# Router logits of a gated mixture-of-experts block: gate stationary in four column strips, one transpose a group

## The chip, the cores and the metric

One NeuronCore of a Trainium2 chip. The time is device microseconds of one execution, the median of the runs shown. The kernel before took 246.28 us (three runs, 246.27 to 246.29).

## The reference

A block of a vision-language model on 64 x 64 tokens of 128 features (4096 tokens): a gated attention-like step and then a gated mixture of experts with a shared expert.

```python
x = x + tanh(g_xattn) * xattn(layernorm(x), ctx)       # masked scores ctx.ctx^T of each sequence, applied to layernorm(x)
n = layernorm(x)
shared = silu(n @ sw1.T) @ sw2.T                       # hidden 512
gate_logits = n @ gate_w.T                             # 4096 tokens x 8 experts
top, idx = top_k(gate_logits, 2); gates = softmax(top)
x = x + tanh(g_ffn) * (shared + sum over the 2 chosen e of gates[e] * (silu(n @ w1[e].T) @ w2[e].T))
```

All values are fp32. What is changed is the line `gate_logits = n @ gate_w.T`.

## The kernel before

The 4096 tokens are 32 tiles of 128 tokens, in 8 groups (GROUPS) of G = 4 tiles. Each engine has its own instruction stream, written out by hand; semaphores order the streams. Two stages follow each other.

The routing stage runs `for s in range(GROUPS)` on each engine, in an order that works on several groups at once. For group s, TensorE (PE) transposes the normalised tokens n into `ps_n` (`transpose_n`, L962), ScalarE (ACT) copies them to `nT` (`evacuate_nT`, L557), PE makes the logits (`logits`, L971: stationary the transposed tokens of a tile, moving the 8 columns of the gate, one matmul a tile, each issued as two instructions since the data is fp32), and VectorE (DVE) runs `choose` (L708 to L733): the two largest logits, their indices, one-hot rows and a running count `so_far` (L726). PE then turns the counts into positions (`positions`, L980 and L981, which waits for `so_far`), and DVE's `place` (L743 on) turns these into row numbers, by which GpSimd (POOL) scatters the rows of n to DRAM (L485), with a memset of `spacer` (L491) between them.

In the same loop PE also makes the attention scores of a later group (`score(s + 3)`, L941 and L945), applies the scores of another (`apply_scores(s + 2)`, L955), and works through "units" of the shared expert (`shared_units`, L1001 up, L1009 down, handed out to the steps by `UNTIL`). ACT, in strict order, does `evacuate_nT`, then `centre_and_scale` (q, L542), `normalise` (n, L552) and `after_units` (sT, L566; the shared output, L569). DVE, besides `choose` and `place`, does `mask_scores` (L684), `residual` (L692, with the statistics behind it), `statistics1` (L649) and, in odd steps, `norms` (L669 to L676) ahead of `choose`.

PE's order in step s: in odd steps `apply_scores(s + 2)`; `transpose_n(s)`; `score(s + 3)` (in the last steps one shared unit); `logits(s)`; in step 0 `score(3)`; in even steps up to 4 `apply_scores(s + 2)`; `early` shared units (7 in odd steps up to 5, else 3); `positions(s)`; the remaining units.

At about 94 us the expert stage begins: PE transposes the gathered rows (L1063), multiplies them by the experts' weights (L1089 up, L1112 down), ACT applies silu (L611) and the gates (L617), POOL scatters the results (L512), and the groups are added up and stored.

Bank 2 holds `ps_n`; bank 3 holds `ps_logit`, `ps_pos` and two small counts. `logits(s)` may overwrite `ps_logit` once `pos_read` says that `place(s - 1)` has run.

Of the kernel before, what the change touches and what calls it, by code (L numbers as in the profile page):

```python
# [5 lines left out]
def flamingo_gated_moe(nc, xP, ctxT, g_both, sw1T, sw2T, w1T, w2T, gateT, outP):  # L6
# [9 lines left out]
    P = 128  # L16
# [3 lines left out]
    H = sw1T.shape[1]  # L20
    E = gateT.shape[1]
    K = 2
# [86 lines left out]
    with stack:  # L109
# [3 lines left out]
        def sem(name):  # L113
            return stack.enter_context(nc.semaphore(name))
# [13 lines left out]
        w1_ring = sb("w1_ring", [D, W_RING, H])  # L128
        gT = sb("gT", [D, E])

# [76 lines left out]
        ps_s, ps_q, ps_n = bank[0], bank[1], bank[2]  # L207
        ps_logit, ps_pos = bank[3][:, 0:G * E], bank[3][:, G * E:(1 + PARTS) * G * E]
        ps_gc = bank[3][:, (1 + PARTS) * G * E:(1 + PARTS) * G * E + E]
# [31 lines left out]
        nT_psum = sem("nT_psum")  # L241
        nT_done = sem("nT_done")
        logit_psum = sem("logit_psum")
        route = sem("route")
# [282 lines left out]
        def _(act):  # L527
# [27 lines left out]
            def evacuate_nT(g):  # L555
                act.wait_ge(nT_psum, g + 1)
                act.activation(nT[:, group(g)], ps_n[:, :], ACT.Copy).then_inc(nT_done, 1)  # L557

            def after_units(some):
                for u in some:  # L560
                    g, j = divmod(u, UNITS)
                    if j % 2 == 0 and in_range(g):
                        i = HC * g + j // 2
                        act.wait_ge(sup_psum, i + 1)
                        at_least(act, sdown_done, g - 1)
                        act.activation(sT[:, g % 2, j // 2], ps_sup[i % 2][:, :], ACT.Silu).then_inc(sT_done, 1)  # L566
                    if j == UNITS - 1 and in_range(g - 1):
                        act.wait_ge(sdown_done, g)
                        act.activation(shared[:, group(g - 1)], ps_so[g - 1][:, :], ACT.Copy, scale=tanh_g[:, 1:2])\  # L569
                            .then_inc(shared_out, 1)  # L570
# [10 lines left out]
            for s in range(GROUPS):  # L581
                evacuate_nT(s)
                some = units_of(s)
                if s % 2 == 0:
# [53 lines left out]
        def _(dve):  # L638
# [62 lines left out]
            def choose(g):  # L701
# [5 lines left out]
                for t in range(G):  # L707
                    dve.max(out=top[:, g * G + t, :], in_=ps_logit[:, t * E:(t + 1) * E]).then_inc(top_done, 1)  # L708
                dve.wait_ge(top_done, G * (g + 1))
                for t in range(G):  # L710
                    dve.max_index(out=top_at[:, j, t, :], in_max=top[:, g * G + t, :], in_values=ps_logit[:, t * E:(t + 1) * E])\
                        .then_inc(top_at_done, 1)
# [222 lines left out]
        def _(pe):  # L935
# [22 lines left out]
            def transpose_n(g):  # L958
                at_least(pe, nT_done, g)
                for t in range(G):  # L960
# [3 lines left out]

            def logits(g):
                if g == 0:
                    pe.wait_ge(gT_in, 16)
                pe.wait_ge(nT_done, g + 1)
                at_least(pe, pos_read, g)
                for t in range(G):  # L970
                    last = pe.matmul(ps_logit[:, t * E:(t + 1) * E], nT[:, tile(g, t)], gT[:, :], start=True, stop=True)  # L971
                last.then_inc(logit_psum, 1)

# [54 lines left out]
            for s in range(GROUPS):  # L1028
# [8 lines left out]
                else:  # L1037
                    shared_units(some[:1])
                logits(s)
                if s == 0:  # L1040
                    score(3)
                rest = some if in_range(s + 3) else some[1:]
                if s % 2 == 0 and in_range(s + 2):
                    apply_scores(s + 2)
                early = 7 if s % 2 == 1 and in_range(s + 2) else 3
                shared_units(rest[:early])
# [142 lines left out]
```

## Time and profile before

| | |
|---|---|
| median of the runs | 246.28 us |
| profiled execution, its own time | 248.79 us |
| its span | 247.1 us |
| PE busy (matmul / weight load) | 234.0 us (95%) / 205.5 us (83%) |
| DVE, ACT, POOL busy | 125.8 us (51%), 131.6 us (53%), 160.6 us (65%) |
| logits matmuls, L971 | 64 instructions, 8.8 us busy |
| mean granted TensorE clock | 0.977 of full speed |

The profiled execution is one run with the hardware profiler on; its span runs from the first to the last instruction. Times inside it are microseconds from the start of the span. PE's busy time is modelled for pipelined matmuls, so consecutive instructions overlap in it: the pace of a run of matmuls is read from the starts of what comes before and after. "PEld" is the weight load that goes with each matmul.

### The profile page before, as it was taken

How to read it: one execution, taken by the hardware profiler on the slowest of the kernel's cores; microseconds unless marked ns; L12 is line 12 of the kernel's file. 1: busy time of each engine (PE TensorE's matmuls, PEld its weight loads, DVE VectorE, ACT ScalarE, POOL GpSimd, SP SyncE). 2: the span in 40 equal slices, each digit the busy share in tenths (PEclk: the TensorE clock that was granted, in tenths of full speed). 3: DMA queues.
4: the chain of work that ended last, by engine and by line, in shares of the span. 5: the costliest groups of instructions: out<-in, count | busy, mean ns of one | idle time of the engine just before them, and what ended most of it. 6: DMA issues, size and time to landing. Idle time of an engine off the chain costs nothing.

```text
span 247.1 us, 5957 instructions
## 1 busy us (share of the span) xinstructions
PE 234.0 (95%) x1670; PEld 205.5 (83%) x1670; DVE 125.8 (51%) x554; ACT 131.6 (53%) x294; POOL 160.6 (65%) x212
## 2 busy tenths in 40 slices
PE   7989958999899999999999999999999999999983
PEld 4646737786786777999999999999999999999953
DVE  3698984888898745818952033220122210266303
ACT  2567336246665553465555665556655556655550
POOL 4656487778887777068777778778764454456640
PEclk9999995599999999999999999999999999999999
DMA  5995311111172571245667664767777877699834
GB/s 171 316 407 215 99 44 36 54 49 44 56 205 73 123 217 55 79 130 161 151 163 186 182 179 119 204 191 220 223 211 213 233 204 217 199 317 369 266 143 151
DMA packets 30175, 42.46 MB, mean 172 GB/s; under 512 B 5200, under 2 KB 16208, under 8 KB 29888
## 3 DMA queue, kind: packets, MB, share of 16 engines
q1 hardware_dynamic: 25248, 32.56, 45.0%
q0 software_dynamic: 4320, 8.99, 10.0%
q10 hardware_dynamic: 576, 0.53, 0.6%
q8 instruction: 15, 0.25, 0.4%
q14 instruction: 16, 0.13, 0.2%
HBM read 29.97 MB, written 12.09 MB: 170 GB/s over the span
## 4 chain that ended last, share of the span: by engine, by line
PE 81%; DVE 12%; ACT 3%; issue 2%; POOL 0%; DVEq 0%; ACTq 0%
PE bank L1112 26%; PE bank L1089 25%; PE bank L1009 8%; PE bank L1001 6%; PE bank L1063 3%; PE bank L971 2%; PE bank L955 2%; PE bank L1016 2%; DVE stats L649 2%; PE bank L945 2%; PE bank L1151 2%; PE bank L1144 1%; DVE xres L692 1%; ACT n L552 1%; ACT q L542 1%
## 5 line engine op out<-in xcount | busy, mean ns | idle before, releaser
L512 POOL DMA_INDIRECT y_rows<-y,dest x71 | 69.5, 979 | 44.1 <-ACT y L617 33.7
L485 POOL DMA_INDIRECT expert_rows<-n,slot x64 | 62.6, 979 | 23.7 <-issue 13.1
L1112 PE MATMUL bank<-w,hT 128*128 x568 | 74.5, 275 | 0.0
L1089 PE MATMUL bank<-xT,w_ring 128*128 128x128 f32 (+1 forms) x432 | 73.9, 308 | 0.0
L1112 PEld LDWEIGHTS bank<-w,hT 128*128 128x128 f32 x568 | 71.3, 192 | 1.6
L611 ACT ACTIVATE hT<-bank 128x512 f32<-128x512 f32 x71 | 42.4, 597 | 35.7 <-PE bank L1089 35.6
L1089 PEld LDWEIGHTS bank<-xT,w_ring 128*128 128x128 f32 x432 | 59.3, 192 | 1.8
L887 DVE COPY xT<-bank 128x512 f32<-128x512 f32 (+2 forms) x19 | 12.4, 654 | 83.2 <-PE bank L1063 76.8
L1009 PEld LDWEIGHTS bank<-sw,sT 128*128 128x128 f32 x224 | 29.8, 197 | 9.7 <-issue 9.6
L617 ACT ACTIVATE y<-bank,gate 128x128 f32<-128x128 f32 x71 | 26.1, 367 | 21.3 <-PE bank L1112 20.9
L566 ACT ACTIVATE sT<-bank 128x512 f32<-128x512 f32 x28 | 16.5, 592 | 28.2 <-PE bank L1001 28.2
L1009 PE MATMUL bank<-sw,sT 128*128 128x128 f32 x224 | 30.6, 281 | 0.0
L1001 PE MATMUL bank<-nT,sw 128*128 128x512 f32 x56 | 29.8, 623 | 0.0
L552 ACT ACTIVATE n<-xres,shift,rstd 128x128 f32<-128x128 f32 x32 | 13.1, 482 | 7.0 <-POOL shift L443 3.7
L649 DVE BATCH_NORM_STATS2 stats<-xres 128x6 f32<-128x128 f32 x64 | 13.9, 280 | 2.9 <-DMA xres<-in_xP 2.6
L542 ACT ACTIVATE q<-xres,shift,rstd 128x128 f32<-128x128 f32 x32 | 13.1, 482 | 3.8 <-POOL shift L443 3.8
L491 POOL MEMSET spacer<- 128x400 f32 x31 | 13.9, 448 | 0.0
L971 PEld LDWEIGHTS bank<-gT,nT 128*128 128x128 f32 x64 | 8.6, 209 | 3.9 <-ACT nT L557 2.5
L1063 PE MATMUL bank<-ident,x_ring 128*128 128x128 f32 x71 | 10.9, 273 | 0.0
L971 PE MATMUL bank<-gT,nT 128*128 128x8 f32 x64 | 8.8, 265 | 1.9 <-ACT nT L557 1.9
L945 PEld LDWEIGHTS bank<-kT 128*128 128x128 f32 x64 | 10.2, 226 | 0.5
L955 PEld LDWEIGHTS bank<-q,scores 128*128 128x128 f32 x64 | 8.7, 209 | 2.2 <-issue 1.3
(147 smaller groups left out, 227.5 us busy)
## 6 DMA issues: line engine op xcount, KB each, us to landing
w_ring<-in_w1T SPq DMA_DIRECT2D x54, 256.0 KB, 3.5
x_ring<-expert_rows SPq DMA_DIRECT2D x71, 66.0 KB, 2.4
w<-in_w2T SPq DMA_DIRECT2D x2, 1024.0 KB, 12.0
kT<-y_rows SPq DMA_DIRECT2D x8, 256.0 KB, 6.5
out<-xres SPq DMA_DIRECT2D x8, 256.0 KB
nT<-y_rows SPq DMA_DIRECT2D x7, 256.0 KB, 4.1
xres<-in_xP SPq DMA_DIRECT2D x3, 512.0 KB, 6.7
kT<-in_ctxT SPq DMA_DIRECT2D x3, 512.0 KB, 7.1
```

What stands on the lines that cost most here:

```text
L485: pool.indirect_dma_start(out=x_dram[:, :], out_offset=bass.IndirectOffsetOnAxis(ap=slot[:, i, k:k + 1], axis=0), in_=n[:, i, :], in_offse ...
L512: pool.indirect_dma_start(out=y_dram[:, :], out_offset=bass.IndirectOffsetOnAxis(ap=dest[:, b:b + 1], axis=0), in_=y[:, j], in_offset=None ...
L566: act.activation(sT[:, g % 2, j // 2], ps_sup[i % 2][:, :], ACT.Silu).then_inc(sT_done, 1)
L611: act.activation(hT[:, b % H_SLOTS], ps_up(b)[:, :], ACT.Silu).then_inc(hT_done, 1)
L617: act.activation(y[:, b % Y_RING], ps_y(b), ACT.Copy, scale=gate[:, b:b + 1]).then_inc(y_done, 1)
L649: dve.bn_stats(stats[:, which, g % 2, t, :], xres[:, tile(g, t)]).then_inc(part_done, 1)
L971: last = pe.matmul(ps_logit[:, t * E:(t + 1) * E], nT[:, tile(g, t)], gT[:, :], start=True, stop=True)
L1001: pe.matmul(ps_sup[i % 2][:, :], sw1[:, j // 2 * P:(j // 2 + 1) * P], nT[:, group(g)], start=True, stop=True).then_inc(sup_psum, 1)
L1009: last = pe.matmul(ps_so[g - 1][:, cols], sT[:, (g - 1) % 2, c, cols], sw2[:, c * D:(c + 1) * D], start=(c == 0), stop=(c == HC - 1))
L1063: last = pe.transpose(ps_x[:, i * P:(i + 1) * P], x_ring[:, j, 0:D], ident[:, :])
L1089: last = pe.matmul(ps_up(b)[:, j * width:(j + 1) * width], w1_ring[:, w % W_RING, c * P:(c + 1) * P], xT[:, s % X_SETS, i * P:i * P + widt ...
L1112: last = pe.matmul(ps_y(b), hidden(b, c), w2[:, ds(at + c * D, D)], start=(c == 0), stop=(c == HC - 1))
```

## The change

The gate is padded from 8 to 32 columns (STRIP) with zeros on the host. For each tile t of a group the gate becomes the stationary operand and the tile's 128 transposed tokens the moving one; the result, 32 x 128, goes to partitions 32t to 32t + 31 of `ps_strips`, the first 128 columns of bank 2, so that the four tiles use the four column strips of the array and together fill 128 x 128. ACT copies this to `strips` (`evacuate_strips`), directly behind `evacuate_nT` in its order, and PE transposes it once into `ps_logit`, now 128 columns at the end of bank 3, in which tile t has its 8 logits from column 32t. `choose` reads them there.

PE's order is changed with it: `logit_strips(s)` stands where `logits(s)` stood, and `logits(s)`, now the transpose, comes later: in step 0 behind `score(3)`, in steps 2 and 4 behind `apply_scores(s + 2)`, in odd steps behind the first of the shared units, in step 6 directly behind. In odd steps `early` is one smaller in turn. `transpose_n(s)` now waits for the copy of the strips of the group before, since they share bank 2.

```diff
-    E = gateT.shape[1]
+    E = w1T.shape[1] // H
+    STRIP = gateT.shape[1]
...
-        ps_logit, ps_pos = bank[3][:, 0:G * E], bank[3][:, G * E:(1 + PARTS) * G * E]
+        ps_logit, ps_pos = bank[3][:, 3 * P:3 * P + G * STRIP], bank[3][:, G * E:(1 + PARTS) * G * E]
+        ps_strips = bank[2][:, 0:P]
...
+            def evacuate_strips(g):
+                act.wait_ge(strips_psum, g + 1)
+                at_least(act, logit_psum, g)
+                act.activation(strips[:, :], ps_strips, ACT.Copy).then_inc(strips_done, 1)
...
                 evacuate_nT(s)
+                evacuate_strips(s)
...
-                    dve.max(out=top[:, g * G + t, :], in_=ps_logit[:, t * E:(t + 1) * E]).then_inc(top_done, 1)
+                    dve.max(out=top[:, g * G + t, :], in_=ps_logit[:, t * STRIP:t * STRIP + E]).then_inc(top_done, 1)
...
             def transpose_n(g):
-                at_least(pe, nT_done, g)
+                at_least(pe, strips_done, g)
...
-            def logits(g):
+            def logit_strips(g):
                 if g == 0:
                     pe.wait_ge(gT_in, 16)
                 pe.wait_ge(nT_done, g + 1)
+                for t in range(G):
+                    last = pe.matmul(ps_strips[t * STRIP:(t + 1) * STRIP, :], gT[:, :], nT[:, tile(g, t)], start=True, stop=True)
+                last.then_inc(strips_psum, 1)
+
+            def logits(g):
+                pe.wait_ge(strips_done, g + 1)
                 at_least(pe, pos_read, g)
-                for t in range(G):
-                    last = pe.matmul(ps_logit[:, t * E:(t + 1) * E], nT[:, tile(g, t)], gT[:, :], start=True, stop=True)
-                last.then_inc(logit_psum, 1)
+                pe.transpose(ps_logit, strips[:, :], ident[:, :]).then_inc(logit_psum, 1)
...
-                logits(s)
+                logit_strips(s)
                 if s == 0:
                     score(3)
+                    logits(s)
                 rest = some if in_range(s + 3) else some[1:]
                 if s % 2 == 0 and in_range(s + 2):
                     apply_scores(s + 2)
-                early = 7 if s % 2 == 1 and in_range(s + 2) else 3
+                elif s % 2 == 1:
+                    shared_units(rest[:1])
+                    rest = rest[1:]
+                if s > 0:
+                    logits(s)
+                early = 6 if s % 2 == 1 and in_range(s + 2) else 3 - s % 2
                 shared_units(rest[:early])
                 positions(s)
...
-        "gateT": np.asarray(inputs["L0_ffn_gate_w"]).T,
+        "gateT": np.pad(np.asarray(inputs["L0_ffn_gate_w"]), ((0, P // 4 - E), (0, 0))).T,
```

## Rows read from the trace of the kernel before

**Rows 1.** The page, span in 40 slices: PE's busy tenths in each.

```profile
PE   7989958999899999999999999999999999999983
```

**Rows 2.** Waits, 13 to 98 us: who waited for whom, total us, times, longest.

```profile
DVE top L708 <- PE bank L971: 7.7, 4, 3.3
...
DVE where L743 <- PE bank L981: 0.5, 1, 0.5
DVE xres L692 <- PE bank L955: 0.5, 2, 0.4
```

**Rows 3.** Timeline of PE, 20 to 112 us: start, us, instruction, idle before and releaser.

```profile
37.39 0.19 PE L980 MATMUL bank<-counted,before 128*128 128x32 bf16 x1 [3.19 <-DVE so_far L726]
...
38.98 0.59 PE L941 MATMUL bank<-ident 128*128 128x512 bf16 x1 [0.83 <-DVE scores L684]
...
80.22 0.21 PE L980 MATMUL bank<-counted,before 128*128 128x64 bf16 x1 [0.37 <-DVE so_far L726]
...
81.66 1.05 PE L971 MATMUL bank<-gT,nT 128*128 128x8 f32 x8
82.56 1.14 PE L1009 MATMUL bank<-sw,sT 128*128 128x128 f32 x8
...
89.38 1.14 PE L1009 MATMUL bank<-sw,sT 128*128 128x128 f32 x8
...
92.15 0.21 PE L980 MATMUL bank<-counted,before 128*128 128x64 bf16 x1
```

**Rows 4.** Stretches of PE: length, busy (instructions), granted clock, DMA share, GB/s.

```profile
37.40:38.00 0.60, 0.60 (x6) 0.96 0.00 0
...
48.00:48.50 0.50, 0.50 (x3) 0.81 0.44 135
```

**Rows 5.** Chain that ended last, in order of time: start, us, what.

```profile
39.57 1.71 PE bank L945 x8
...
42.78 1.91 PE bank L955 x8
...
53.40 0.89 PE bank L945 x8
```

**Rows 6.** The page, costliest groups: busy us, mean ns, idle before.

```profile
L617 ACT ACTIVATE y<-bank,gate 128x128 f32<-128x128 f32 x71 | 26.1, 367 | 21.3 <-PE bank L1112 20.9
...
L1063 PE MATMUL bank<-ident,x_ring 128*128 128x128 f32 x71 | 10.9, 273 | 0.0
```

**Rows 7.** Timeline of PE, 10 to 66 us, around step 0.

```profile
18.58 1.03 PE L971 MATMUL bank<-gT,nT 128*128 128x8 f32 x8 [0.92 <-ACT nT L557]
19.46 0.38 PE L941 MATMUL bank<-ident 128*128 128x512 bf16 x1
...
20.57 1.06 PE L955 MATMUL bank<-q,scores 128*128 128x128 f32 x8
...
25.38 1.13 PE L955 MATMUL bank<-q,scores 128*128 128x128 f32 x8 [0.18 <-issue]
```

**Rows 8.** Timeline of DVE, the pieces of `choose` in steps 0, 2 and 7.

```profile
19.71 0.39 DVE L708 MAX8 top<-bank 128x8 f32<-128x8 f32 x4 [0.58 <-PE bank L971]
...
20.84 0.20 DVE L714 CAST expert<-top_at 128x8 f32<-128x8 uint32 x1
...
21.89 1.59 DVE L731 COPY counted<-so_far 128x8 bf16<-128x8 bf16 x1
...
42.82 0.39 DVE L708 MAX8 top<-bank 128x8 f32<-128x8 f32 x4 [3.33 <-PE bank L971]
...
89.63 0.39 DVE L708 MAX8 top<-bank 128x8 f32<-128x8 f32 x4 [2.89 <-PE bank L971]
...
90.76 0.42 DVE L714 CAST expert<-top_at 128x8 f32<-128x8 uint32 x1
...
91.76 0.33 DVE L726 TENSOR_TENSOR_SCAN so_far<-restart,counted 128x80 bf16<-128x80 bf16 x1
```

**Rows 9.** Timeline of POOL: the memset of pad, and one of spacer.

```profile
21.70 1.75 POOL L477 MEMSET pad<- 128x1980 f32 x1
...
90.70 0.45 POOL L491 MEMSET spacer<- 128x400 f32 x1
```

More of the change, by code:

```diff
@@ L128, in flamingo_gated_moe @@
         w1_ring = sb("w1_ring", [D, W_RING, H])
-        gT = sb("gT", [D, E])
+        gT = sb("gT", [D, STRIP])
+        strips = sb("strips", [P, P])
         ident = sb("ident", [P, P])
@@ L242, in flamingo_gated_moe @@
         nT_done = sem("nT_done")
+        strips_psum = sem("strips_psum")
+        strips_done = sem("strips_done")
         logit_psum = sem("logit_psum")
@@ L707, in choose @@
                 for t in range(G):
-                    dve.max(out=top[:, g * G + t, :], in_=ps_logit[:, t * E:(t + 1) * E]).then_inc(top_done, 1)
+                    dve.max(out=top[:, g * G + t, :], in_=ps_logit[:, t * STRIP:t * STRIP + E]).then_inc(top_done, 1)
                 dve.wait_ge(top_done, G * (g + 1))
                 for t in range(G):
-                    dve.max_index(out=top_at[:, j, t, :], in_max=top[:, g * G + t, :], in_values=ps_logit[:, t * E:(t + 1) * E])\
+                    dve.max_index(out=top_at[:, j, t, :], in_max=top[:, g * G + t, :], in_values=ps_logit[:, t * STRIP:t * STRIP + E])\
                         .then_inc(top_at_done, 1)
```

## The prediction, made before the changed kernel was run

> **What bounds the kernel now.** I read the profile in this order: the slices, the chain that ended last, the waits of the routing stage (13 to 98 us), and then the timelines of PE, DVE, ACT and POOL around each group's logits. The slices [rows 1] show PE at 90% or more from the twelfth slice (68 us) to nearly the end, and the chain from `positions(7)` on is PE alone: what PE gains or loses before that reaches the end, and nothing the change touches lies behind it. So only the routing stage is to be worked out, eight steps, one for each group of four tiles.
>
> In that stage PE is not the only bound. DVE waits for the logits matmuls 7.7 us in four waits [rows 2]. Those are steps 0, 2, 6 and 7; in steps 1, 3, 4 and 5 `choose` starts directly behind other DVE work. From the logits of step 2 to `so_far` of step 5 DVE waits for PE only 1.0 us in all beside it: 0.5 in `place` and 0.5 in `residual` [rows 2]. And PE waits for DVE at `positions(1)` (3.19 us) and `positions(5)` (0.37 us) [rows 3]. So the path goes PE, logits(2), DVE from 42.82 to 80.2 us, positions(5), and then PE again. After the 3.19 us wait the granted clock falls to half, at about 37.9 us, and is back at about 48.2 [rows 4]; eight fp32 instructions then take 1.71 us where they take 0.89 at full clock [rows 5].
>
> **What the change does to one group.** Removed: eight logits instructions (each matmul is two), 0.89 us at full clock: each streams only 8 columns but loads 128. Added: eight instructions that stream 128 columns against a 32-column gate (a time S, below), a ScalarE copy of 128x128 out of PSUM (0.37 us, as the y copy of the same shape [rows 6]), and one transpose, 0.27 us long [rows 6], which holds PE's stream for 0.11 (0.89 / 8). Moved: `logits` goes behind `score(3)` in step 0, behind `apply_scores` in steps 2 and 4, behind one shared unit in steps 3, 5 and 7, and behind nothing in step 6 and, in effect, in step 1 (its first unit is empty). No DMA moves; the gate's load grows from 4 to 16 KB, is issued before any compute, and is first used at 18.58.
>
> **The unknown price S.** No instruction of the trace uses a part of the array. Upper end: the four strips follow each other, eight instructions of 128 columns, 0.89 (the score matmuls [rows 5]). Lower end: four strips at once, two passes of 0.11, 0.22. I take 0.56: the two passes of one strip use the same columns and so follow one another, and if matmuls start in the order of the program, only the second pass of one strip can run beside the first of the next: five slots of 0.11. It is an estimate, about midway, and both ends stay in the range.
>
> The Trainium skill ("TensorE: Matmul & The Clock Gate", Part 3) says that matmuls on different column strips run at the same time, starting about 4 ns apart; by it alone S would be near 0.22, which is rival C. The Trainium skill ("TensorEngine Tiling (Array Packing)", Key Properties) also says that a change of the tiling mode drains the engine; here the mode changes twice a group, and by it PE would give back most of the gain, which belongs to rival D. No row can show either, all being 128x128.
>
> **Step 0, taken as 0.** Strips start at 18.58 as the logits did [rows 7] and hold PE to 19.14; `score(3)` takes 1.11 (19.46 to 20.57 [rows 7]), so the transpose runs 20.25 to 20.53 and `choose(0)` starts 0.10 later (the step from 18.58 + 1.03 to 19.71 [rows 7, 8]), at 20.63: 0.92 late. What covers it is a stall: the copy at L731 took 1.59 us, 21.89 to 23.48 [rows 8], because POOL's memset of `pad` ran 21.70 to 23.45 [rows 9]. Starting 0.92 later it still ends at 23.48. The cover has an edge: the cast at L714 would move from 20.84 to 21.76, 0.06 past the start of that memset, and a cast can be held too: at 90.76 it took 0.42, ending with a spacer memset (90.70 + 0.45 [rows 8, 9]). Held to 23.48, it would be followed by the 0.85 us that lie between it and L731 (21.04 to 21.89) and a free copy of 0.2: 24.5 in place of 23.48. That is rival B. On ACT the strips' copy waits about 0.9 us, and n(1), q(3) and the first `sT` are queued behind it; PE takes them up before `apply_scores(3)`, which starts at 25.38 when DVE has finished `residual(2)` [rows 7], so 0.
>
> **Step 1, taken as 0.** PE now waits for ACT's copy: last strip matmul out, 0.10, 0.37, 0.10; some 0.5 us more PE time. It is hidden by the 3.19 us that PE idles before `positions(1)` [rows 3]. If that cover were gone it would cost 0.5.
>
> **Step 2, +0.7.** At low clock. `score(5)` ends at 41.28 [rows 5]. Before, DVE starts `choose(2)` at 42.82 [rows 8]. Now: strips 0.56 x 1.71/0.89 = 1.08, `apply_scores(4)` 1.91 [rows 5], transpose 0.22, and 0.06 to DVE: 44.55, 1.73 late. The 1.0 us that DVE waited further on is used up, so `so_far(5)` and with it `positions(5)` come 0.7 late. ACT's q(5) is queued behind the copy too, some 3.5 us late; it is wanted only at `apply_scores(5)`, behind `positions(2)` and more shared units: 0.
>
> **Steps 3 to 5, taken as 0.** PE saves 0.89 - 0.56 - 0.11 = 0.22 in each, but it waits for DVE at `positions(5)` anyway [rows 3]; that wait swallows it.
>
> **Step 6, +0.5.** Nothing stands between strips and transpose. From the strips' first matmul: the last starts at 0.45 and ends 0.25 later, 0.10 to ACT, 0.37, 0.10 to PE, 0.11: 1.38 where the logits held PE 0.89 [rows 3, 5]. Before, `positions(6)` found `so_far` just done; three units still follow, so no further wait.
>
> **Step 7, +0.7.** PE saves 0.22, but one of the three units that covered DVE's chain now lies ahead of the transpose. From `choose(7)` at 89.63 to the end of L726 (91.76 + 0.33) DVE needs 2.46 [rows 8]; the three units took 89.38 to 92.15 [rows 3], so two take 1.85. From the transpose's start `so_far` is done at 0.27 + 0.10 + 2.46 = 2.83, PE arrives at 0.11 + 1.85 = 1.96: a new wait of 0.87. Net 0.65.
>
> **Sum.** 0.73 + 0.49 + 0.65 = 1.87, say 1.9. The profiled execution took 248.79 (span 247.1) and would take about 250.7. The median of the runs shown is 246.28, 1 percent less; I carry the difference over unchanged: 248.2 us.
>
> **Rivals.**
> A, the other side: the clock does not fall. PE ends step 1's work 0.5 later, so its idle time before `positions(1)` shrinks from 3.19 to about 2.7 us. For it: the fall came only at 37.9, when the wait was over [rows 4], so it may be a close thing. Against: DVE still sets 37.39, and most of the idle time is left. It decides from the point where the granted clock stays 1.00 through 38 to 48. Then `choose(2)` starts at 38.98 [rows 3] + 1.11 + 0.56 + 0.89 + 0.38 = 41.92, 0.9 early, and DVE's waits of 1.0 fall away; with steps 6 and 7 that is -1.9 + 1.15 = -0.8: 245.5.
> B: the cast of step 0 hits the memset. +1.0 on DVE, for which the waits show no break before 38 us that would take it up [rows 2]: 249.2. For it: the margin by the rows is 0.06 us on the wrong side. Against: S below 0.50 avoids it.
> C: the strips run together, S = 0.22. Step 2 gives 43.9, +0.1 after the waits; step 6 +0.15, step 7 -0.56 + 0.87: +0.5, 246.8.
> D: the change doesn't do what it says: the strips do not overlap, S = 0.89 (or they do, and leaving and entering the full array costs 0.14 each, as a last matmul needs beyond its pace: 1.03 against 0.89 [rows 7]; 0.84 then). Step 0 collides for sure (+1.0), step 2 is +1.4 after the waits, step 6 +0.8, step 7 +1.0: +4.2, 250.5.
> E: the clock stays up and the cast collides: -0.9 + 1.0 - 1.0 + 1.15 = +0.2, 246.5.
>
> **How the numbers follow.** Forecast 0.30, A 0.15, B 0.16, C 0.12, D 0.17, E 0.10. Every case is uncertain by some 0.7 us, for DVE's copies and casts hit POOL's work at other places once they shift (1.59 for L731, 0.42 for the cast [rows 8]). The bound for a change that can be told is 0.2%, 0.5 us. Slower: forecast, B, D and half of C, 0.69; same: E and half of C, 0.16; faster: A, 0.15. The range reaches down to A and up to D's near side: 245.3 to 250.3, which leaves out about half of A and of D. The forecast's own range, with B, is 247.5 to 249.8.
>
> **What would show it.** In the profile after: strips' eight instructions from first start to last in about 0.5 us at full clock (S; 0.15 would be C, 0.8 D); L731 or the cast stalled until about 23.5; the wait of `positions(1)` between 2.5 and 3 us with the clock at half behind it; `choose(2)` near 44.5; `positions(5)` near 80.9; a PE idle of about 0.7 in step 6 before the transpose and of about 0.9 in step 7 before `positions(7)`. The forecast is wrong if DVE is not the bound between 43 and 80 us, or if the clock stays up.

## The result and the profile after

| | before | after |
|---|---|---|
| median of the runs (lowest to highest) | 246.28 us (246.27 to 247.46) | 249.64 us (249.43 to 249.97) |
| profiled execution, its own time | 248.79 us | 249.97 us |
| its span, mean granted clock | 247.1 us, 0.977 | 248.2 us, 0.986 |

The changed kernel is slower: ratio 1.0102, interval 1.0064 to 1.0140. That is +3.4 us, where the forecast was +1.9 (248.2) and the range ended at 250.3. The two profiled executions differ by 1.2 us only. So two things need an account: what the change did to the order of the work, and why the medians differ by 2.2 us more than the traces do.

The page of the kernel after, slices: PE's busy tenths, and the granted clock.

```profile
PE   7979858995898999999999999999999999999983
PEclk9999995999999999999999999999999999999999
```

Against [rows 1] slices 3, 5, 10 and 13 are thinner, the tenth most (56 to 62 us, from 9 to 5): PE works less and waits more in the routing stage. The clock's digit of 5 stands in one slice.

Timeline of PE after, steps 0, 2, 5 to 7: start, us, instruction, idle before and releaser. L981 is the strips, L987 the transpose, L995 `positions`, L966 `apply_scores`, L1016 and L1024 the units.

```profile
18.21 0.43 PE L981 MATMUL bank<-nT,gT 128*32 128x128 f32 x8 [0.92 <-ACT nT L562]
18.57 0.39 PE L952 MATMUL bank<-ident 128*128 128x512 bf16 x1
...
37.04 0.21 PE L995 MATMUL bank<-counted,before 128*128 128x32 bf16 x1 [3.01 <-DVE so_far L737]
...
40.86 0.66 PE L981 MATMUL bank<-nT,gT 128*32 128x128 f32 x8
41.45 2.03 PE L966 MATMUL bank<-q,scores 128*128 128x128 f32 x8
43.31 0.27 PE L987 MATMUL bank<-ident,strips 128*128 128x128 f32 x1
...
80.63 0.21 PE L995 MATMUL bank<-counted,before 128*128 128x64 bf16 x1 [0.74 <-DVE so_far L737]
...
82.16 0.42 PE L981 MATMUL bank<-nT,gT 128*32 128x128 f32 x8
82.98 0.33 PE L987 MATMUL bank<-ident,strips 128*128 128x128 f32 x1 [0.40 <-ACT strips L567]
83.15 1.06 PE L1024 MATMUL bank<-sw,sT 128*128 128x128 f32 x8
...
88.37 1.02 PE L1016 MATMUL bank<-nT,sw 128*128 128x512 f32 x2
89.33 0.42 PE L981 MATMUL bank<-nT,gT 128*32 128x128 f32 x8
89.68 1.16 PE L1024 MATMUL bank<-sw,sT 128*128 128x128 f32 x8
90.68 0.27 PE L987 MATMUL bank<-ident,strips 128*128 128x128 f32 x1
90.79 1.02 PE L1016 MATMUL bank<-nT,sw 128*128 128x512 f32 x2
...
93.36 0.21 PE L995 MATMUL bank<-counted,before 128*128 128x64 bf16 x1 [0.65 <-DVE so_far L737]
```

These answer to [rows 3] and [rows 7]. The strips themselves are cheap: 0.36 us from their first start to the next instruction (18.21 to 18.57, 89.33 to 89.68), where the logits held PE 0.89. The transpose takes 0.11 (90.68 to 90.79). What has grown is the waiting: at `positions(5)` 0.74 us where it was 0.37, at `positions(7)` 0.65 where there was none, and in step 6 0.40 for ACT's copy.

Waits of the kernel after, 13 to 98 us: who waited for whom, total us, times, longest.

```profile
DVE top L719 <- PE bank L987: 10.0, 4, 4.5
...
PE bank L995 <- DVE so_far L737: 7.4, 5, 3.0
```

DVE's wait for the logits, 7.7 us in [rows 2], is now 10.0 us. PE's wait for `so_far`, two places of 3.19 and 0.37 us in [rows 3], is now five places and 7.4 us. TensorE's work became shorter and the chain between the two engines longer. Part of the growth belongs to the profiled execution of before and not to the change, as the waits of a second execution of before show (b0_again, below).

### The profile page after: what moved, and what is told of

The parts are those of the page before. It is cut to its first block, busy times and chain, and to the rows that moved or that the text cites. A ratio compares the mean times of both kernels' runs of the same rounds, so it can differ in the third digit from the quotient of the medians.

```text
span 248.2 us, 5983 instructions
## 1 busy us (share of the span) xinstructions
PE 229.4 (92%) x1673; PEld 198.0 (80%) x1678; DVE 126.3 (51%) x554; ACT 133.7 (54%) x302; POOL 160.3 (65%) x212
## 4 chain that ended last, share of the span: by engine, by line
PE 67%; DVE 26%; issue 3%; ACT 2%; DMA 1%; POOL 0%; DVEq 0%
PE bank L1133 26%; PE bank L1110 25%; DVE stats L660 5%; PE bank L1024 3%; PE bank L1084 3%; DVE top_at L722 2%; PE bank L1016 2%; DVE xres L703 2%; DVE mv L663 2%; DVE scores L695 2%; PE bank L1172 2%; PE bank L956 1%; DMA xres<-in_xP 1%; PE bank L1165 1%; PE bank L966 1%
## 5 line engine op out<-in xcount | busy, mean ns | idle before, releaser
L1024 PEld LDWEIGHTS bank<-sw,sT 128*128 128x128 f32 x224 | 28.7, 192 | 9.0 <-issue 8.9
L1024 PE MATMUL bank<-sw,sT 128*128 128x128 f32 x224 | 29.7, 276 | 0.0
L1016 PE MATMUL bank<-nT,sw 128*128 128x512 f32 x56 | 28.9, 603 | 0.0
L956 PE MATMUL bank<-kT 128*128 128x128 f32 x64 | 9.6, 299 | 2.3 <-DVE scores L695 2.2
L966 PEld LDWEIGHTS bank<-q,scores 128*128 128x128 f32 x64 | 8.7, 208 | 3.1 <-issue 1.9
L914 DVE TENSOR_TENSOR xres<-xres,nT 128x512 f32<-128x512 f32 x7 | 4.8, 693 | 11.3 <-DMA nT<-y_rows 11.2
L966 PE MATMUL bank<-q,scores 128*128 128x128 f32 x64 | 9.7, 299 | 0.8 <-issue 0.8
```

The source lines that it names most:

```text
L966: last = pe.matmul(ps_q[:, cols], scores[:, g % 2, cols], q[:, g % 2, cols], start=True, stop=True)
L1016: pe.matmul(ps_sup[i % 2][:, :], sw1[:, j // 2 * P:(j // 2 + 1) * P], nT[:, group(g)], start=True, stop=True).then_inc(sup_psum, 1)
L1024: last = pe.matmul(ps_so[g - 1][:, cols], sT[:, (g - 1) % 2, c, cols], sw2[:, c * D:(c + 1) * D], start=(c == 0), stop=(c == HC - 1))
```

## The experiments

Two theories stood at the start. T: the 3.4 us are two things, about 2 us of granted clock (before usually runs without the long low stretch of its profiled execution; after always has one behind `positions(1)`) and a smaller part for the order of the work. Rival U: the order costs nearly all of it, and the clock only goes along with it. All runs were compared with executions of the kernel before on the same chip, beside them.

| kernel | edit | median us (lowest to highest, runs) | ratio to before, interval |
|---|---|---|---|
| b0_again | before, nothing changed | 246.51 (246.20 to 250.02, 10) | 0.9985, 0.9958 to 1.0012 |
| a0_again | after, nothing changed | 249.61 (249.51 to 250.25, 4) | 1.0122, 1.0095 to 1.0148 |
| bw_busy | before, PE busy ahead of `positions(1)` | 246.11 (246.04 to 246.39, 10) | 0.9976, 0.9964 to 0.9988 |
| aw_busy | after, the same | 247.42 (247.06 to 248.11, 10) | 1.0028, 1.0013 to 1.0043 |
| bk_early | before, more matmuls at the start of step 0 | 246.68 (246.40 to 250.08, 10) | 1.0021, 0.9988 to 1.0055 |
| bm_moved | bw_busy, old logits at the transpose's places | 247.48 (247.14 to 247.63, 10) | 1.0018, 0.9994 to 1.0041 |
| aw_2 | aw_busy, transpose directly behind the strips in steps 2, 4 | 246.71 (246.51 to 247.17, 10) | 0.9997, 0.9982 to 1.0013 |
| aw_7 | aw_busy, three units behind the transpose in step 7 | 247.18 (246.52 to 247.56, 10) | 1.0015, 0.9997 to 1.0032 |
| aw_place | aw_busy, strips and transpose where the logits stood | 246.25 (246.05 to 246.83, 10) | 0.9985, 0.9972 to 0.9997 |
| bw_again | bw_busy, nothing changed | 246.16 (246.05 to 246.65, 10) | 0.9975, 0.9953 to 0.9996 |
| aw_best | aw_2, steps 6 and 7 rearranged, register loads earlier | 246.90 (246.65 to 247.83, 10) | 1.0004, 0.9981 to 1.0028 |
| aw_twice | aw_busy, strips issued twice | 248.20 (one run) | |

The marks below are starts in each kernel's profiled execution, read from the timelines of PE and DVE. Since the executions reach their first logits at different times, differences are taken with the first column subtracted (for bm_moved, whose first logits stand elsewhere, as they are).

| kernel | first logits | choose(2) | positions(5) | positions(6) | positions(7) | first expert matmul |
|---|---|---|---|---|---|---|
| before | 18.58 | 42.82 | 80.22 | 85.29 | 92.15 | 98.41 |
| after | 18.21 | 43.63 | 80.63 | 86.03 | 93.36 | 99.59 |
| b0_again | 17.82 | 40.33 | 77.27 | 82.42 | 89.24 | 95.73 |
| a0_again | 18.11 | 42.27 | 79.32 | 84.94 | 92.28 | 99.14 |
| bw_busy | 17.82 | 40.34 | 77.28 | 82.43 | 89.25 | 95.65 |
| aw_busy | 17.76 | 41.05 | 77.95 | 83.12 | 90.72 | 97.00 |
| bm_moved | (18.10) | 41.19 | 78.02 | 83.20 | 90.80 | 97.11 |
| aw_2 | 17.94 | 40.74 | 77.39 | 82.56 | 90.43 | 96.75 |
| aw_place | 17.78 | 40.59 | 77.25 | 82.43 | 89.35 | 95.66 |

**The two kernels once more.** No edit.

> The kernel before, unchanged, to read the granted clock of several of its executions. Theory T (the clock): the profiled execution of before (248.79 us, mean granted clock 0.977, some 10 us at half clock) is not the usual one; executions near 246.3 us show a mean clock of 0.986 or more, one stretch of half clock that is shorter by 3 to 10 us, so that about 2 of the 3.4 us between the medians of before and after are clock and about 1.5 are the schedule. Rival U: executions at 246.3 us show 0.977 as well; the profiled execution is longer for another reason and the schedule costs all 3.4 us.

> The changed kernel, unchanged, beside it. Both theories: 249.4 to 250.0 us, mean clock 0.986 to 0.992. T: executions with 0.992 are not shorter than those with 0.986 by more than 0.3 us, since VectorE and not TensorE sets the pace behind the half-clock stretch; U says nothing of it.

The medians repeat: 246.51 and 249.61, 3.1 us apart. The trace of before differs from that of the rows read for the prediction. Stretches of PE in b0_again: length, busy (instructions), granted clock, DMA share, GB/s.

```profile
19.00:20.00 1.00, 1.00 (x7) 0.50 0.97 410
...
22.00:23.00 1.00, 1.00 (x5) 0.79 0.04 16
...
37.00:38.00 1.00, 0.37 (x4) 1.00 0.20 68
```

And in a0_again:

```profile
19.00:20.00 1.00, 1.00 (x11) 1.00 0.96 401
...
37.00:38.00 1.00, 1.00 (x6) 0.50 0.18 63
...
40.00:41.00 1.00, 1.00 (x13) 0.80 0.04 16
...
60.00:64.00 4.00, 3.45 (x21) 0.61 0.15 51
```

In b0_again the clock falls to half (1.2 of 2.4 GHz) at 19 us, in step 0, and is back before 23; there is no fall at 37. In a0_again there is none at 19, but one at 37, back at about 40.6, and a second at about 61; the profile of after read above has a single one, from 36.7 to 43.3. The timelines of PE show the link: first b0_again, then a0_again.

```profile
33.60 1.05 PE L1009 MATMUL bank<-sw,sT 128*128 128x128 f32 x8
36.64 0.19 PE L980 MATMUL bank<-counted,before 128*128 128x32 bf16 x1 [1.99 <-DVE so_far L726]
```

```profile
32.87 1.05 PE L1024 MATMUL bank<-sw,sT 128*128 128x128 f32 x8
36.92 0.19 PE L995 MATMUL bank<-counted,before 128*128 128x32 bf16 x1 [3.00 <-DVE so_far L737]
```

The slow stretch in step 0 makes PE late, so it idles 1.99 us instead of 3.00 us for the same `so_far(1)`, and the clock stays up behind that wait. The low stretch of 10 us in the rows of before [rows 4] belongs to an execution that had no early fall (the scores of step 0 at full pace [rows 7]) and idled 3.19 us [rows 3].

Waits of b0_again, 13 to 98 us:

```profile
DVE top L708 <- PE bank L971: 5.9, 4, 3.1
...
PE bank L980 <- DVE so_far L726: 4.2, 4, 2.0
```

So at a usual time PE of the old kernel already waits for `so_far` in four places, and DVE waits 5.9 us for the logits, not 7.7.

How usual the execution of the rows was: of 91 executions of the kernel before in these runs, 42 had a mean clock of 0.99 or more (median 246.5 us), 18 one of 0.98 to 0.99 (246.9), 29 one of 0.976 to 0.978 (247.3, from 246.6 to 248.9); two more, at 0.973, took 250.0 and 250.4. The profiled 248.79 at 0.977 is at the far end of the third group, 1.5 us above its median, so the length of the low stretch is not the whole of its excess.

**Holding the clock up.** Twelve matmuls that write a bank nothing reads go ahead of `positions(1)`, in both kernels:

```diff
                 shared_units(rest[:early])
+                if s == 1:
+                    keep_warm(12, ps_so[1])
                 positions(s)
```

> The kernel before with 12 matmuls of zeros (512 columns, into a bank that nothing reads then) ahead of positions(1), where TensorE idles 3.2 us: TensorE is kept busy and the clock should stay up. T: mean clock 0.995 or more; if usual executions of before already have a short half-clock stretch the time changes by less than 0.7 us (245.6 to 246.5). U: the clock rises from 0.977 and the time falls by 2 us or more, to 244.3 or less.

> The changed kernel with the same 12 matmuls ahead of positions(1). T: mean clock 0.995 or more, choose(2) about 2 us earlier (near 41.5 instead of 43.6 us), and the time falls by 1.5 to 2.2 us to 247.4 to 248.2; against the kernel before with the same matmuls 1.5 to 2 us stay: the schedule's own cost. U: falls as much as before falls, so that 3.4 us stay between the two.

After gains 2.2 us (249.61 to 247.42), before 0.4 (246.51 to 246.11): that speaks for T and against U, which wanted the same gain in both. What is left between the two, 1.3 us with no fall at 37 in either, is a cost without that clock; T had put it at 1.5 to 2. T's mean clock of 0.995 was missed too: the profiled executions show 0.993 (before still has its early fall) and 0.989 (after has one near 60). `positions(1)` stands 18.83 us behind the first strips in after and in aw_busy alike (37.04 - 18.21, 36.59 - 17.76), so there the twelve matmuls fill a wait and delay nothing. The marks agree on the first half of the gain: from a0_again to aw_busy, choose(2) comes 0.87 earlier and positions(5) 1.02. Another 0.8 comes behind 80 us, where a0_again has a held DVE cast in step 6 and a wait of 0.58 us ahead of the gathered rows that aw_busy has not. I can't say whether the clock or chance has put these there. The remaining 0.35 us between the two traces (18.11 - 17.76) lies ahead of the first logits, where the kernels do the same. Aw_busy still has a fall of 3.4 us near 60. It has no price that can be told: such a stretch takes about 0.007 off the mean clock (1.7 of 245 us), and the six executions of aw_busy at 0.998 or more had a median of 247.4 us, the four at 0.993 or less 247.5.

**What makes the early fall harmless.** Before, with eight instead of four matmuls ahead of the first logits:

```diff
-                    keep_warm(4)
+                    keep_warm(8)
```

> The kernel before with 8 in place of 4 matmuls of zeros in step 0, where TensorE waits 0.9 us for nT(0). In the kernel before the clock usually falls at 19 us and is back at 22.4, behind cover; TensorE then reaches positions(1) 1.2 us later and idles there 2.0 us instead of 3.2. Theory (the length of that idle time decides on the second fall): without the early fall TensorE idles about 3 us before positions(1), the clock falls at 37 to 38 us, and the kernel gets slower, 247.2 to 248.9. Rival (a low clock is simply lost time): no fall at 19, none at 37, 245.6 to 246.2.

Timeline of PE, and one stretch, in bk_early:

```profile
37.01 0.19 PE L980 MATMUL bank<-counted,before 128*128 128x32 bf16 x1 [3.19 <-DVE so_far L726]
```

```profile
37.00:38.00 1.00, 0.99 (x6) 0.59 0.12 42
...
40.00:41.00 1.00, 1.00 (x9) 0.71 0.04 16
```

The mechanism came as expected, in the one trace: no early fall, an idle time of 3.19 us, a fall at 37. The price did not: 246.68, the same as before, and 246.42 for the profiled execution. The fall lasts some 3.4 us here, not 10. Choose(2) comes 0.93 later than in b0_again, measured from the first logits (41.64 - 18.20 against 40.33 - 17.82), and positions(5) 0.01 earlier (77.64 - 18.20 against 77.27 - 17.82): in the old order DVE has slack between steps 2 and 5 that takes the short stretch up. So the fall at 37 alone does not explain after's 2 us. The new order uses that slack up: in aw_busy, with no fall at 37, the 0.77 us of choose(2) are still 0.73 at positions(5).

**Order or strips.** The old eight logits instructions, moved to the places of the transpose (PE's order of after, without strips and without ACT's copy); and the strips with their transpose directly behind them, where the logits stood (PE's order of before):

```diff
# bm_moved, against before (and 12 matmuls as above)
-                logits(s)
                 if s == 0:
                     score(3)
+                    logits(s)
...
+                elif s % 2 == 1:
+                    shared_units(rest[:1])
+                    rest = rest[1:]
+                if s > 0:
+                    logits(s)
-                early = 7 if s % 2 == 1 and in_range(s + 2) else 3
+                early = 6 if s % 2 == 1 and in_range(s + 2) else 3 - s % 2
# aw_place, against after (and 12 matmuls as above)
                 logit_strips(s)
+                logits(s)
                 if s == 0:
                     score(3)
-                    logits(s)
...
-                elif s % 2 == 1:
-                    shared_units(rest[:1])
-                    rest = rest[1:]
-                if s > 0:
-                    logits(s)
-                early = 6 if s % 2 == 1 and in_range(s + 2) else 3 - s % 2
+                early = 7 if s % 2 == 1 and in_range(s + 2) else 3
```

> The kernel before with the 12 matmuls (clock up, 246.1) and with its eight logits instructions kept, but moved to the places where the changed kernel has its transpose: the reordering alone, without strips or ScalarE's copy. Theory (the order costs, the strips themselves save): choose(2) 0.9 us late, a wait of 0.8 to 0.9 us before positions(7), 247.6 to 248.0, more than the whole change with its 247.4. Rival (the way through ScalarE costs): within 0.3 us of 246.1.

> The changed kernel with the 12 matmuls and with the old order: strips and transpose stand directly one behind the other where the logits stood, with 7 and 3 units behind them as before, so that TensorE waits some 0.4 us for ScalarE's copy in each step. Theory (the order is what costs): choose(2) only 0.2 us late, no new wait before positions(7), 246.1 to 246.6 us, within 0.5 of the kernel before with the same matmuls. Rival (the way through ScalarE costs): 247.2 us or more.

> The kernel before with the 12 matmuls once more, as the mark for the two kernels beside it: 246.0 to 246.3 us.

The order alone costs 1.0 to 1.4 us (bm_moved against bw_busy: 1.0018 - 0.9976 of 246.5 us by the ratios, 247.48 - 246.11 by the medians, which are from two chip sessions), and its marks lie within 0.15 us of aw_busy's everywhere. The strips alone cost nothing that can be told (aw_place 246.25 against bw_again 246.16, run on the same chip: 0.1 us by the medians, 0.25 by the ratios, whose intervals overlap), though PE then waits for ACT's copy in every step. Timeline of PE in aw_place:

```profile
39.40 0.43 PE L981 MATMUL bank<-nT,gT 128*32 128x128 f32 x8
40.22 0.33 PE L987 MATMUL bank<-ident,strips 128*128 128x128 f32 x1 [0.40 <-ACT strips L567]
40.38 1.06 PE L966 MATMUL bank<-q,scores 128*128 128x128 f32 x8
...
89.35 0.20 PE L995 MATMUL bank<-counted,before 128*128 128x64 bf16 x1
```

And in bw_busy, the same step:

```profile
39.34 0.96 PE L971 MATMUL bank<-gT,nT 128*128 128x8 f32 x8
40.16 1.14 PE L955 MATMUL bank<-q,scores 128*128 128x128 f32 x8
```

From strips to `apply_scores` PE now spends 0.98 us (39.40 to 40.38) where the logits held it 0.82 here and 0.88 to 0.90 in steps 0, 6 and 7, and no wait is left before `positions(7)`. So the 0.40 us of waiting for ACT, which the later transpose hides, make a group about 0.1 to 0.2 us dearer than the old logits, and aw_place shows that this costs 0.1 us in all, by the medians. Hiding it by moving the logits back costs DVE some ten times that.

**Which steps.** The transpose back to its place in steps 2 and 4 alone; and, from aw_busy, a third unit behind the transpose of step 7:

```diff
# aw_2, against aw_busy
                 logit_strips(s)
+                if s in (2, 4):
+                    logits(s)
...
-                if s > 0:
+                if s > 0 and s not in (2, 4):
# aw_7, against aw_busy
-                early = 6 if s % 2 == 1 and in_range(s + 2) else 3 - s % 2
+                early = 6 if s % 2 == 1 and in_range(s + 2) else 3
```

> The changed kernel with the 12 matmuls, and in steps 2 and 4 the transpose directly behind the strips, ahead of apply_scores: TensorE waits some 0.4 us for ScalarE's copy, choose(2) starts 0.4 us earlier. Theory (VectorE is the bound from choose(2) to positions(5)): positions(5) comes about 0.4 us earlier, 247.0. Rival (TensorE is the bound there): the two waits of 0.4 are added, 247.8 to 248.2.

> The changed kernel with the 12 matmuls (clock up), and in step 7 three units instead of two behind the transpose. Theory: the new wait of 0.9 us before positions(7) is cover that the reordering took away; it goes, and the time falls by 0.7 to 0.9 us from 247.4 to 246.5 to 246.7. Rival: what follows (the counts, the first rows) is not ready earlier, and the time stays within 0.2 us of 247.4.

Aw_2 gains 0.7 us: positions(5) and positions(6) are those of bw_busy to within 0.02 us, with the first column subtracted. So steps 2 and 4 cost 0.7 us through DVE. The rest, 0.6 by the medians (246.71 against 246.11), is step 7; the profiled execution, one of three in ten that took 247.1, shows 1.0 there. Timelines of PE there, first aw_2, then aw_7:

```profile
90.43 0.21 PE L995 MATMUL bank<-counted,before 128*128 128x64 bf16 x1 [1.21 <-DVE so_far L737]
```

```profile
90.86 0.21 PE L995 MATMUL bank<-counted,before 128*128 128x64 bf16 x1
...
92.95 0.41 PE L1086 MATMUL bank<-ident,x_ring 128*128 128x128 f32 x2 [0.84 <-issue]
```

In aw_7 the wait at `positions(7)` has gone as expected, but 0.84 us come back ahead of the first gathered rows, as a wait that names no engine. It gained 0.24 us by the medians, far less than expected and not clear of the noise (1.0015 against 1.0028, with intervals that overlap).

**Both together.** Aw_2, with one unit ahead of the transpose and three behind in steps 6 and 7, and with PE's two register loads of the first blocks' weight numbers, which stood ahead of the expert stage, moved ahead of step 6:

```diff
+                if s == 6:
+                    pe.wait_ge(w2_in, 32)
+                    pe.wait_ge(tables_done, 1)
+                    set_weights(0)
+                    set_weights(1)
...
-                elif s % 2 == 1:
+                elif s % 2 == 1 or s == 6:
                     shared_units(rest[:1])
...
-                early = 6 if s % 2 == 1 and in_range(s + 2) else 3 - s % 2
+                early = 6 if s % 2 == 1 and in_range(s + 2) else 3
...
-            pe.wait_ge(w2_in, 32)
-            pe.wait_ge(tables_done, 1)
-            set_weights(0)
-            set_weights(1)
```

> The changed kernel with the 12 matmuls and an order of its own: transpose directly behind the strips in steps 2 and 4, one unit between them and three units behind them in steps 6 and 7, and TensorE's two register loads for the expert stage ahead of step 6 instead of ahead of the first gathered rows. Theory: no wait of TensorE above 0.2 us from step 6 to the expert stage; the strips' saving of 0.3 us in steps 6 and 7 comes through: 245.3 to 245.9, under the kernel before with the matmuls. Rival (the wait of 0.8 us ahead of the gathered rows is not the register loads): that wait stays and the time is 246.3 to 246.8.

Timeline of PE in aw_best:

```profile
79.12 0.63 PE L973 MATMUL bank<-ident,n 128*128 128x128 f32 x4 [0.98 <-issue]
...
92.63 0.42 PE L1098 MATMUL bank<-ident,x_ring 128*128 128x128 f32 x2
```

The expectation was missed: 246.90, no better than aw_2. The wait ahead of the gathered rows is gone, and one of 0.98 us stands where the loads are now. The loads can be seen, as the instructions that touch `weight_at` (line, queue, operation, count: duration in ns, least, median and most; first and last start in us):

```profile
L1036 PEldq TENSOR_LOAD <-weight_at x71: 296/302/669, 78.0 to 228.7; - x71
```

The first load starts at 78.0, where the wait begins, so the two semaphore waits that were moved with the loads were over by then; and a long and a usual load are 0.97 us together. So the wait is the loads', 0.8 to 1.0 us in which PE's instruction stream is held, and it is hidden where PE still has issued work to do. In aw_2 a wait for DVE stands ahead of them and none behind; in aw_7 it is the other way round.

**The price of the strips.** The four tiles' instructions issued twice, writing the same values again:

```diff
-                for t in range(G):
+                for t in [*range(G), *range(G)]:
```

> The changed kernel with the 12 matmuls, and the four strips' matmuls of each group issued twice over (the second set writes the same values), for the price of the strips alone. From the first strip instruction to the next full-array one it is 0.36 us for eight instructions. If the four strips stream at once, sixteen take two passes of 0.11 more, 0.58; if 0.36 is all per instruction, 0.72; one after the other, 1.25.

Timelines of aw_twice in step 0, PE, then DVE, then POOL:

```profile
17.86 0.64 PE L981 MATMUL bank<-nT,gT 128*32 128x128 f32 x16 [0.92 <-ACT nT L562]
18.43 0.39 PE L952 MATMUL bank<-ident 128*128 128x512 bf16 x1
...
23.72 0.18 PE L995 MATMUL bank<-counted,before 128*128 128x32 bf16 x1 [1.29 <-DVE so_far L737]
```

```profile
21.05 1.70 DVE L725 CAST expert<-top_at 128x8 f32<-128x8 uint32 x1
```

```profile
20.98 1.75 POOL L482 MEMSET pad<- 128x1980 f32 x1
```

Sixteen instructions hold PE 0.57 us where eight hold it 0.36. A second set costs 0.21, two passes of 0.11, so the four strips do run beside each other, and the rest of the first set, 0.15, is a price that a set pays once. There is a second one on the way in: behind a pair of L1016, which holds PE 0.86 (90.79 to 91.65), the strips start at 0.96 (88.37 to 89.33), 0.10 late. The old logits stood 0.96 behind such a pair once, in step 6 of b0_again and bw_busy; but behind eight score matmuls at full clock the strips always start at 0.98 or 0.99 (38.41 to 39.39 in aw_busy) and the logits at 0.89 (38.45 to 39.34 in bw_busy). Together a group's strips and transpose take 0.36 + 0.10 + 0.11 = 0.57 us of PE against 0.89: 0.32 saved, and 0.24 in step 2, where aw_busy needs 2.44 us from the scores to the next unit (38.41 to 40.85) and bw_busy 2.68 (38.45 to 41.13).

The same run shows, by a shift of 0.2 us, the collision that the prediction called rival B. The cast starts 0.07 us behind the start of `pad`'s memset and is held to its end, 1.70 us instead of 0.17.

## Why the prediction was right, and where it was not

**Direction, mechanism and range: right.** The change is slower, and the stage, the steps and the engines are those of the working. That the time fell into the range owes something to its width of 5 us: 249.64 lies nearer to rival B's 249.2, whose collision did not happen, than to the forecast. What follows compares the terms, with the profiled pair first, on which the sum was made. Counted from the first logits, the pair differs by +0.78 at positions(5), +0.33 in step 6, +0.47 in step 7: 1.58, against 0.73 + 0.49 + 0.65 = 1.87 predicted.

**Step 0 at nothing: right, and as narrow as said.** Timelines of DVE and of POOL after:

```profile
20.07 0.39 DVE L719 MAX8 top<-bank 128x8 f32<-128x8 f32 x4 [1.30 <-PE bank L987]
...
21.20 0.17 DVE L725 CAST expert<-top_at 128x8 f32<-128x8 uint32 x1
21.40 0.23 DVE L726 TENSOR_TENSOR pick<-expert,expert_row 128x64 f32<-128x64 f32 x1
...
22.22 0.91 DVE L742 COPY counted<-so_far 128x8 bf16<-128x8 bf16 x1
```

```profile
21.34 1.75 POOL L482 MEMSET pad<- 128x1980 f32 x1
```

Counted from the first logits `choose(0)` came 0.73 late (0.92 predicted, since S was taken too large), and the stall of the copy shrank from 1.59 [rows 8] to 0.91. The cast cleared the memset by 0.14 us. Rival B did not happen here, but aw_twice shows that it exists and costs what was worked out: positions(1) 19.85 us behind the first strips (37.71 - 17.86) where after and aw_busy have 18.83, +1.02 against the 1.0 predicted. The Trainium skill ("SBUF — State Buffer", Who interferes with whom) says that DVE's copies and casts can need a port pair that GpSimd holds for a whole instruction, and that whoever issues first blocks the other. The traces agree: the cast and the copy are held to the memset's end, and the tensor-tensor operation at 21.40, inside the memset, takes its usual 0.23.

**Step 1 at nothing: right.** PE waits for ACT there too (0.40), and the idle time before `positions(1)` covers it, 3.01 us in place of 3.19.

**S: wrong, and of little weight.** S was taken as 0.56, midway between 0.22 and 0.89; it is 0.36 and 0.10 on the way in. What was wrong is the argument that the two passes of a strip must follow each other and so make five slots: the second set of aw_twice would then have cost four slots, 0.44 us, and it cost 0.21. So the rate was rival C's, and the price, 0.46 with the way in, lies between C's 0.22 and D's 0.89. The Trainium skill ("TensorE: Matmul & The Clock Gate", Part 3) says that matmuls on different strips run at the same time; the second set's 0.21 agrees. The Trainium skill ("TensorEngine Tiling (Array Packing)", Key Properties) says that a change of mode drains the engine; the 0.15 and 0.10 us fit that, though no run shows what they are. Rival C's +0.5 did not come in the profiled pair either: C too counted on 1.0 us of DVE's slack in step 2, and 0.40 was used (next). ACT's copy took 0.28 us, not 0.37.

**Step 2: right in sum, by two errors.** `choose(2)` came 1.18 late on the profiled pair (1.73 predicted): the strips took 0.59 at low clock, not 1.08. DVE's slack was taken as 1.0 us, and 0.40 of it was used (1.18 - 0.78). At positions(5) that gives 0.78, beside 0.73 predicted. At full clock the same term is 0.7 us (aw_busy against bw_busy: 0.77 at choose(2), 0.73 at positions(5)), and aw_2 shows that the moved transposes of steps 2 and 4 are its cause. Steps 3 to 5 were put at nothing; aw_2 moved steps 2 and 4 together, so how the 0.7 divides between them is open, and the working had left step 4, whose transpose stands behind `apply_scores` too, out of it.

**Steps 6 and 7: right in sum.** Step 6 was to cost 0.49; on PE it is 0.10 (0.99 from strips to the next unit, 82.16 to 83.15, where the logits held 0.89) and in the profiled pair 0.33, with a DVE cast held up. At full clock aw_busy has 0.02 there and 0.78 in step 7, where 0.65 was predicted. The wait at `positions(7)` was 0.65 and 0.93 (0.87 predicted).

**The step that failed: carrying the difference over to the median.** The sum was made on an execution of before with a low clock from 38 to 48 us, and the difference of 1 percent between that execution and the median was carried over unchanged. That is right only if the usual executions of both kernels lose as much as the profiled one did. They don't. Before, at its usual time, has a short low stretch that costs nothing that lasts: in step 0 in b0_again (246.41), at 37 in bk_early, the same kernel with four more matmuls in step 0 (246.42). After, in each of the two profiled executions without added work, has one at 37, and its order has no slack for it. On the usual pair, b0_again and a0_again, choose(2) comes 1.65 late instead of 1.18, positions(5) 1.76 instead of 0.78, and the first expert matmul 3.12 instead of 1.55. These 1.6 us more, less the 0.3 by which the sum was too high, are nearly the 1.4 between forecast and result. The prediction's rival A asked whether the change would keep the clock up; the question to put was what before usually loses by its clock. The rows had a hint: the median lay 2.5 us below the profiled execution, and nothing in the working asked where these were.

**Rival A's price.** With the clock held up behind `positions(1)` after takes 247.4, not 245.5. A took before's loss at low clock as something that a full clock gives back, and the runs that set the median had not lost it.

**What stays open.** Why the profiled execution of before lost 1.5 us more than most others with its mean clock. Why before can fall early, as in the traces of b0_again, bw_busy and bw_again, and after doesn't: strips alone, in the old order (aw_place), have no early fall either, and in bm_moved and aw_busy, with `score(3)` ahead, there is none, but the runs don't say what in step 0 decides it. Nor is it settled how much of the 2.2 us that aw_busy gains is the fall at 37 and how much the waits behind 80 us. Strips in the old order were run only with the twelve matmuls, so what they do without them is not known. One execution of after with a mean clock of 0.992 took 249.66, no less than those at 0.986, so the mean alone doesn't tell the price. It matters where the stretch lies.

## What to carry to other kernels

Before a sum is made on a profiled execution, compare its time with the median; if they differ by more than the change is worth, find what the execution had (a low clock, above all) and ask which executions of the changed kernel will have it too. An operation that feeds another engine's chain is not made cheaper by being moved back behind other work, even when its own engine then waits less: in this kernel the move cost 1.0 to 1.4 us, and the wait it hid, 0.4 us a group, cost about 0.1 us in all where it stood. Of all kernels run here, the best were the old kernel with twelve idle-filling matmuls (246.1, ratio 0.9976 and 0.9975) and the strips in the old order with the same (246.25, ratio 0.9985): together with that filler, strips are worth nothing either way.

## What the runs showed of the hardware that was not expected

- A low stretch of TensorE's clock can prevent another. With the clock at half from 19 to about 22.4 us (b0_again), PE idles 2.0 us before `positions(1)` and the clock stays up; without it (bk_early, after, a0_again) PE idles 3.0 to 3.2 us and the clock falls at 37. A stretch of 3.4 us at half clock cost nothing that can be told in the old order, at either place (246.41 and 246.42 for the profiled executions). Of the twenty executions of bw_busy and bw_again the nine with a mean clock of 0.992 or 0.993 had a median of 246.10 us, the eleven at 0.997 or more 246.16.
- Eight fp32 instructions on four column strips hold PE 0.36 us, sixteen 0.57; behind full-array matmuls they start about 0.10 late. The copy between strips and transpose leaves PE idle 0.40 us when nothing stands between.
- Two register loads on PE (0.30 us the median one, 0.67 the longest) hold its stream 0.8 to 1.0 us when it has no issued work left; in the waits this stands as "issue".
- DVE's cast of 128 x 8 values took 1.70 us in place of 0.17 behind a memset of GpSimd's that started 0.07 us earlier, and 0.17 when the memset started 0.14 us later.
